# Attention scores in pairs of 64-row matmuls, with rotated keys in PSUM and the values projected ahead

## The diff under test

Queries and keys of the two heads now share one tile, one head on partitions 0 to 63 and the other on 64 to 127. A score step is four pairs of matmuls with 64 rows each: key by query, key remainder by query, key by query remainder, and a row of ones by the negative maximum. The maximum is taken for both heads in one reduction. The rotated key or query is built in PSUM: VectorE multiplies by the cosine and adds, GpSimd multiplies by the sine. The values of all heads are projected before the first unit, with tokens on the partitions, and their bias goes through the output weights once. Probability sums are kept in two accumulators, one of VectorE and one of GpSimd, which TensorE adds. The sums are turned into columns of a 128 by 8 tile by DMA, inverted there, stored to DRAM and spread back, except in the last unit.

```diff
-ITEM = [("k", 0), ("q", 0), ("k", 1), ("v", 0), ("v", 1)]
-ITEM_AT = [-5, -3, -1, 0, 2]
-TILES_AT = {2: 3, 3: 3, 4: 3, 5: 3, 6: 4}
+ITEM = [("q", 0), ("k", 0), ("k", 1)]
+ITEM_AT = [-16, -14, -11]
+RAW_AFTER, TERM_AFTER, ADD_AFTER, LOW_AFTER = 1, 3, 4, 5
+PAIRS_FROM, NEG_AT, TURN_AT = -9, -2, -1
+FIRST_SUM, DVE_SUMS = 2, {7: 5}
+POOL_SUMS = {4: 3, 6: 4, 7: 6, 9: 7}
+DEN_AT, DEN_COPY_AT, BACK_AT, STORE_AT, SPREAD_AT, NORM_AT = 11, 12, 14, 14, 15, 19
+V_GROUPS, V_BANKS = 2 * KB, 3
+V_FROM, V_STEP = -13, 4
...
         @block.gpsimd
+            def sin_term(U, j):
+                q = ITEMS * U + j
+                pool.wait_ge(swapped[q % 2], 16 * 4 * (q // 2 + 1))
+                nc.gpsimd.tensor_tensor(t[:, q % 2, 1, :], t[:, q % 2, 1, :], rope[:, 1, half_cols(ITEM[j][1])],
+                                        ALU.mult).then_inc(sin_done, 1)
...
         @block.scalar
+                nc.scalar.activation(dst[:, cols], turned[:], ACT.Copy).then_inc(hi_done, 1)
...
         @block.vector
+            def cos_term(U, j):
...
+                nc.vector.tensor_tensor(turned[:], t[:, q % 2, 0, :], rope[:, 0, half_cols(ITEM[j][1])], ALU.mult).then_inc(cos_done, 1)
+            def add_terms(U, j):
...
+                nc.vector.tensor_tensor(turned[:], turned[:], t[:, q % 2, 1, :], ALU.add).then_inc(add_done, 1)
+            def low_part(U, j):
...
+                nc.vector.tensor_tensor(lo[:, cols], turned[:], hi[:, cols].bitcast(F32), ALU.subtract).then_inc(lo_done, 1)
+            def pair_max(U, n):
...
+                nc.vector.tensor_reduce(mx[:, qt, :, kh], max_out(U, n)[:], AX.X, ALU.max).then_inc(max_read, 1)
+            def first_sum(U):
...
+                nc.vector.tensor_tensor(acc_d[:, U % 2, :, :], slot(U, 0), slot(U, 1), ALU.add).then_inc(sum_dve, 1)
+            def back(U):
...
+                nc.vector.reciprocal(den_col[:], den_col[:]).then_inc(back_done, 1)
...
         @block.tensor
+            def project_values(v):
...
+                nc.tensor.matmul(out, x_hi[:, toks], wv_hi[:, dims], start=True, stop=False)
+                nc.tensor.matmul(out, x_lo[:, toks], wv_hi[:, dims], start=False, stop=False)
+                nc.tensor.matmul(out, x_hi[:, toks], wv_lo[:, dims], start=False, stop=True).then_inc(v_done, 1)
+            def max_scores(U, n):
...
+                for i in range(2):
+                    last = nc.tensor.matmul(max_out(U, n)[:, i, :], q_hi[U % Q_RING][MINE[i], qt * P:(qt + 1) * P],
+                                            k_hi[U % 2][MINE[i], half_cols(kh)], start=True, stop=True)
...
             def scores(g):
+                for i in range(2):
+                    nc.tensor.matmul(st[:, i, :], k_hi[par][MINE[i], keys], qh[MINE[i], :], start=True, stop=False)
+                for i in range(2):
+                    nc.tensor.matmul(st[:, i, :], k_lo[par][MINE[i], keys], qh[MINE[i], :], start=False, stop=False)
+                for i in range(2):
+                    nc.tensor.matmul(st[:, i, :], k_hi[par][MINE[i], keys], ql[MINE[i], :], start=False, stop=False)
...
-                    nc.tensor.matmul(st[:, i, :], k1[U % 2, i][:, rows], q1[U % 2, i][:], start=True, stop=False)
-                    last = nc.tensor.matmul(st[:, i, :], k2[U % 2, i][:, rows], q2[U % 2, i][:], start=False, stop=True)
+                    last = nc.tensor.matmul(st[:, i, :], one_row[MINE[i], :], neg_row[par][MINE[i], :], start=False, stop=True)
...
             def denominators(U):
+                terms = [acc_p, acc_d[:, U % 2, :, :]] + ([slot(U, KB - 1)] if last_unit else [])
+                for n, term in enumerate(terms):
+                    for i in range(2):
+                        last = nc.tensor.matmul(misc[i * HD:(i + 1) * HD, :], ones[:], term[:, i, :],
+                                                start=(n == 0), stop=(n == len(terms) - 1))
...
             for g in range(FIRST, LAST):
                 if main_at(g) is not None:
                     scores(g)
+                if pair_at(g) is not None:
+                    max_scores(*pair_at(g))
+                if unit_at(g, TURN_AT) is not None:
+                    turn_max(unit_at(g, TURN_AT))
...
+                if main_at(g - 1) is not None:
+                    values(g - 1)
+                if back_at(g, DEN_AT) is not None:
+                    denominators(back_at(g, DEN_AT))
                 if item_at(g) is not None:
                     project(*item_at(g))
...
+                for v in v_at(g):
+                    project_values(v)
```

More of the change, by code:

```diff
@@ L621, in attention_stage @@
         st = ps("st", [P, 2, BANK])
[L622 to L627, removed]
+        max_ps = ps("max", [P, 2, BANK])
+        o_ps, misc, proj, turned = ps("o_ps", [P, BANK]), ps("misc", [P, BANK]), ps("proj", [P, BANK]), ps("turned", [P, BANK])
+        out_ps = [max_ps[:, 0, :], max_ps[:, 1, :], proj[:], turned[:]]
+        v_ps = [st[:, 0, :], st[:, 1, :], o_ps[:]]
         x_hi, x_lo = sb("x_hi", [P, SEQ], F32R), sb("x_lo", [P, SEQ], F32R)
@@ L636, in attention_stage @@
         wo = sb("wo", [P, UNITS, P])
[L637 to L647, removed]
@@ L648, in attention_stage @@
-        vp = [sb(f"vp{i}", [P, KB, P]) for i in range(2)]
-        m = sb("m", [P, 2, BANK])
+        w_raw = sb("w_raw", [P, 2, 2 * P])
+        w_hi, w_lo = sb("w_hi", [P, 2, 2 * P], F32R), sb("w_lo", [P, 2, 2 * P], F32R)
+        k_hi, k_lo = ([sb(f"k_{h}{par}", [P, SEQ], F32R) for par in range(2)] for h in ("hi", "lo"))
+        q_hi, q_lo = ([sb(f"q_{h}{i}", [P, OWN], F32R) for i in range(Q_RING)] for h in ("hi", "lo"))
+        neg_row = [sb(f"neg_row{par}", [P, OWN], F32R) for par in range(2)]
@@ L683, in item_at, with pair_at @@
                 U, s = divmod(g - at, KB)
-                if s == 0 and 0 <= U + 1 < UNITS:
-                    return U + 1, j
-            return None
[L688 to L694, removed]
+                if s == 0 and 0 <= U < UNITS:
+                    return U, j
+            return None
+        def pair_at(g):
+            U, n = divmod(g - PAIRS_FROM, PAIRS_MAX)
+            return (U, n) if 0 <= U < UNITS else None
         def unit_at(g, at):
@@ L744, in low_parts, with back_at @@
[L744 to L753, removed]
+        def back_at(g, at):
+            U = unit_at(g, at)
+            return U if U is not None and U < UNITS - 1 else None
@@ new lines, in v_at, with wait_read @@
+        def v_at(g):
+            first = V_STEP * (g - V_FROM)
+            return range(first, first + V_STEP) if 0 <= first < V_GROUPS else []
+        v_on_dve = lambda v: v % 2
+        dve_sums = lambda U: LAST_DVE_SUMS if U == UNITS - 1 else DVE_SUMS
+        pool_sums = lambda U: LAST_POOL_SUMS if U == UNITS - 1 else POOL_SUMS
+        PER_DVE, PER_POOL = 1 + len(DVE_SUMS), len(POOL_SUMS)
+        def wait_read(eng, U, kb):
+            if kb < 2:
+                eng.wait_ge(sum_dve, PER_DVE * U + 1)
+            elif kb in dve_sums(U).values():
+                eng.wait_ge(sum_dve, PER_DVE * U + 2 + list(dve_sums(U).values()).index(kb))
+            else:
+                eng.wait_ge(sum_pool, PER_POOL * U + 1 + list(pool_sums(U).values()).index(max(kb, 3)))
@@ L755, in attention_stage, with max_out @@
+        slot = lambda U, kb: p[:, (KB * U + kb) % RING, :, :]
+        half_cols = lambda half: slice(half * BANK, (half + 1) * BANK)
+        def max_out(U, n):
+            return st if U == 0 and n % 2 else max_ps
         block = ctx.enter_context(nc.Block())
@@ L779, in swap, with turn_den, store_back, spread_back @@
                     sp.dma_start(t[low, q % 2, 1, :], t[top, q % 2, 0, :]).then_inc(swapped[q % 2], 16)
-            for g in range(FIRST, LAST):
[L782 to L785, removed]
+            def turn_den(U):
+                sp.wait_ge(den_copied, U + 1)
+                wait(sp, back_done, U)
+                for i in range(2):
+                    row = den[i * HD:i * HD + 1, :].rearrange("o (q c) -> o q c", q=P)
+                    sp.dma_start(den_col[:, i, :], row).then_inc(den_turned, 16)
+            def store_back(U):
+                sp.wait_ge(back_done, U + 1)
+                sp.dma_start(rden_dram[U].rearrange("i (q c) -> q i c", q=P), den_col[:]).then_inc(rden_stored, 16)
+            def spread_back(U):
+                sp.wait_ge(rden_stored, 16 * (U + 1))
+                wait(sp, norm_done, U)
+                for i in range(2):
+                    sp.dma_start(rden[i * HD:(i + 1) * HD, :], rden_dram[U, i].partition_broadcast(HD)).then_inc(rden_in, 16)
+            for g in range(FIRST, LAST):
+                if unit_at(g, LOAD_AT) is not None and unit_at(g, LOAD_AT) >= 2:
+                    load(unit_at(g, LOAD_AT))
+                if item_at(g - RAW_AFTER) is not None:
+                    swap(*item_at(g - RAW_AFTER))
+                if back_at(g, DEN_COPY_AT) is not None:
+                    turn_den(back_at(g, DEN_COPY_AT))
```

(207 more changed lines are left out.)

336 lines of the change are left out of this document (137 added, 199 removed).

## The computation

```python
# x: (4, 1024, 128); 16 heads of 64; all in float32
x = x + 0.5 * ffn(layernorm(x))          # 64 experts, 8 per token, and a shared one
qkv = (layernorm(x) @ qkv_w + qkv_b).reshape(B, S, 3, 16, 64)
q, k, v = ...                            # each (B, 16, S, 64)
q, k = rope(q), rope(k)                  # r0 = t0*cos - t1*sin; r1 = t1*cos + t0*sin
attn = softmax(q @ k.T / 8)
x = x + (attn @ v).reshape(B, S, 1024) @ out_w + out_b
x = x + 0.5 * ffn(layernorm(x))
```

## Baseline

| what | us |
| --- | --- |
| time, median of three runs | 580.84 (580.44 to 581.92) |
| profiled execution, time / span | 581.01 / 579.2 |
| first projection of the attention, start | 187.7 |
| first score matmul / last values matmul, start to end | 223.3 / 471.6 |
| stretch 250 to 430 us, VectorE busy | 157.4 of 180 |
| the same, TensorE busy / ScalarE / GpSimd | 156.3 / 124.5 / 127.5 |
| granted clock in that stretch | 1.00, and 0.91 in three of nine windows |
| exponential, 128 x 1024 out of PSUM, mean | 1.027 |
| GpSimd sum of probabilities, 128 x 1024, mean | 2.52 |
| three projection matmuls of 512 columns, start to start | 0.70 |

### Profiler output for the unedited kernel

One profiled execution on the slowest core, in us unless ns is written; L12 is line 12 of the kernel. 1 busy time (PEld: TensorE's weight loads), 2 busy tenths in 40 slices (PEclk: granted clock), 3 DMA queues, 4 the chain that ended last, 5 costly groups with the idle time before them and its releaser, 6 DMA issues. The chain is left out here.

```text
span 579.2 us, 6778 instructions; the slowest of 8 cores (570.0 to 579.2 us)
## 1 busy us (share of the span) xinstructions
PE 481.9 (83%) x1954; PEld 315.5 (54%) x1954; DVE 429.5 (74%) x689; ACT 344.0 (59%) x557; POOL 329.8 (57%) x227
## 2 busy tenths in 40 slices
PE   1849999999993368898979878898979973889996
PEld 1537888888872244544535444444434531668884
DVE  4688777777776487878897979898896453876663
ACT  3835666666554547685856748585753323757773
POOL 1563566566546322777766756776775441526664
PEclk9977999999997668999998989999998995979999
DMA  5117867764505211111111010100100004079960
GB/s 170 41 27 171 192 172 174 166 168 118 134 5 141 69 36 33 45 25 32 38 32 38 14 37 19 36 19 19 37 1 0 1 0 144 28 155 263 220 131 19
DMA packets 27061, 45.88 MB, mean 79 GB/s; under 512 B 5328, under 2 KB 16592, under 8 KB 26896
## 3 DMA queue, kind: packets, MB, share of 16 engines
q1 hardware_dynamic: 27024, 45.45, 32.3%
HBM read 38.48 MB, written 0.66 MB: 68 GB/s over the span
## 5 line engine op out<-in xcount | busy, mean ns | idle before, releaser
L250 POOL TENSOR_TENSOR ffn_h_lo<-ffn_h,ffn_h_hi 128x512 fp32r<-128x512 f32 x71 | 91.8, 1293 | 81.7 <-ACT ffn_h_hi L314 81.7
L722 POOL TENSOR_TENSOR attn_acc<-attn_acc,attn_p 128x1024 f32<-128x1024 f32 (+1 forms) x48 | 116.0, 2417 | 12.9 <-ACT attn_p L886 8.6
L886 ACT ACTIVATE attn_p<-attn_st 128x1024 f32<-128x1024 f32 x64 | 65.7, 1027 | 73.9 <-PE attn_st L1082 71.3
L953 DVE TENSOR_REDUCE attn_mx<-attn_max 128x1 f32<-128x512 f32 x128 | 83.9, 686 | 29.0 <-PE attn_max L1053 28.1
L389 DVE TENSOR_TENSOR ffn_sgc<-ffn_bank,ffn_cw_wide 128x512 f32<-128x512 f32 x82 | 56.7, 692 | 43.7 <-ACT ffn_bank L324 41.7
L324 ACT ACTIVATE ffn_bank<-ffn_bank 128x512 f32<-128x512 f32 x82 | 47.7, 582 | 58.8 <-PE ffn_bank L478 58.8
L476 PE MATMUL ffn_bank<-ffn_x_hi,ffn_w_hi 128*128 128x512 f32 x192 | 77.0, 401 | 3.3 <-ACT ffn_up_sb L327 3.2
L477 PE MATMUL ffn_bank<-ffn_x_hi,w_lo 128*128 128x512 f32 x192 | 76.0, 396 | 0.0
L478 PE MATMUL ffn_bank<-ffn_x_lo,ffn_w_hi 128*128 128x512 f32 x192 | 75.2, 392 | 0.0
L1093 PE MATMUL attn_o_ps<-attn_p,attn_vp 128*64 128x512 f32 x256 | 70.6, 630 | 5.1 <-issue 5.0
L810 POOL TENSOR_TENSOR attn_r<-attn_t 128x512 f32<-128x512 f32 x24 | 34.1, 1419 | 69.9 <-DVE attn_t L947 69.9
(11 more groups left out here) (160 smaller groups left out, 872.7 us busy)
## 6 DMA issues: line engine op xcount, KB each, us to landing
ffn_cw_wide<-routing SPq DMA_DIRECT2D x82, 256.0 KB, 4.6
ffn_raw<-in_w_pairs SPq DMA_DIRECT2D x64, 192.0 KB, 6.1
attn_t<-attn_t SPq DMA_DIRECT2D x96, 64.0 KB, 2.0
attn_w_raw<-in_w_attn SPq DMA_DIRECT2D x8, 192.0 KB, 2.7
attn_rope<-in_rope SPq DMA_DIRECT2D x1, 1024.0 KB, 7.0
x_sb<-in_x SPq DMA_DIRECT2D x1, 512.0 KB, 4.9
attn_wo<-in_wo SPq DMA_DIRECT2D x1, 512.0 KB, 7.1
ffn_sh_raw<-in_w_shared SPq DMA_DIRECT2D x2, 192.0 KB, 5.8
```

The costliest lines, as they stand in the source:

```text
L250: nc.gpsimd.tensor_tensor(h_lo[:, k % H_RING, :], h[:, k % H_RING, :], h_hi[:, k % H_RING, :].bitcast(F32), ALU.subtract).then_inc(lo_done, 1)
L722: ns.tensor_tensor(acc[:, heads, :], first, p[:, g % RING, heads, :], ALU.add).then_inc(done, 1)
L886: nc.scalar.activation(p[:, g % RING, :, :], st[:], ACT.Exp, scale=HD ** -0.5).then_inc(exp_done, 1)
L953: nc.vector.tensor_reduce(mx[:, i, qt, kh:kh + 1], max_ps[n % 2][:], AX.X, ALU.max).then_inc(max_read, 1)
```

## Measured

New time over old: 0.921, so faster.

The changed kernel takes 534.69 us (534.05 to 535.58, four runs), beside 580.64 us for the kernel before. The ratio is 0.921, with a 95% interval of 0.919 to 0.923: 46 us less.

A forecast was written before the change was run, and what follows sets the result against it. VectorE was taken to bound the units before, TensorE after, at 26 us a unit: 5 us saved a unit, 40 in all, against 4 us added at the start and 1 at the end, giving 546 us, range 530 to 584.

The forecast's parts named there:

- VectorE is what it waits on: Units between first and last, before the change: about 31 us each, with VectorE busy 157 of 180 us, as the bound.
- the price of a remainder: VectorE before the change: four key remainders of 1,443 ns and two query remainders of 1,756 ns a unit, 5.8 + 3.5 us.
- an allowance of 3 us a unit: VectorE after the change: 20 us a unit, and up to 23 where it meets GpSimd.
- about 0.7 us for a remainder out of PSUM: VectorE after the change: each remainder taken once, from PSUM on all 128 partitions, at about 0.7 us.
- 20 to 23 us of VectorE a unit: Units after the change: VectorE terms 9.7 + 2.1 + 4.2 + 2.6 + 1.5 = 20 us, up to 23 meeting GpSimd.
- 64-row halves run side by side: Score matmuls: 64-row halves overlap as 64-column halves do, so four pairs cost what four full matmuls cost, 1.10 us a step.
- The feared outcome: Score matmuls: halves run in turn, adding 9 us of TensorE a unit; 34 us a unit, kernel 605 us; slower given 0.13.
- the allowance for interleaving: TensorE's unit after the change: its work sums to 24.6 us, raised to 26 us for imperfect interleaving.
- The smaller terms: Outside the units: 4 us added for projecting all heads' values ahead of the first unit, and 1 us at the end.

## Afterwards

### Why the direction was right and the time 11 us too high

**The main cause of the 46 us.** In the kernel before, VectorE's remainders read both operands from SBUF, while GpSimd added probabilities there (it is busy for 168 of the 248 us), and one remainder of 64 by 512 took 1.44 us (keys) or 1.76 us (queries) on average. The maxima stood behind them, and TensorE waited 19.7 us for the maxima and then ran some microseconds at the lower clock. The change puts the rotated tile in PSUM, where additions and remainders take 0.67 to 0.69 us whatever GpSimd does, and halves the number of remainders and maxima. TensorE's idle time in the units falls from 29 to 3 us, which is 26 of the 53 us that the units lost. Two runs show this cause: with the rotated tile placed in SBUF and nothing else changed, the new kernel takes 566.9 us, which gives 32 us of the 46 back; and the kernel before, with GpSimd summing one head in place of two, takes 551.3 us, 29 us less, and its wait for the maxima is 0.3 us. The other 27 us are less work for TensorE in the units (219 to 192 us, part of it by the clock), mainly maxima (34.1 to 19.0 us) and values projected ahead; no run takes these apart.

**"VectorE is what it waits on", with its busy time as the bound.** The engine was right, the reason was not. If busy time were the measure, halving what each maximum reads (34 us less VectorE work) should have given 25 to 32 us; it gave 12. Halving the values matmuls, about 20 us of TensorE's work, gave 8. The prediction took 1,443 ns as the price of a remainder and did not ask why half of the partitions cost twice the time. GpSimd stood in it only as an allowance of 3 us a unit for the kernel after. That the change removed the very thing that made the remainders long was luck, as far as the prediction's reasons go: about 0.7 us for a remainder out of PSUM, for which it gave no row, was right (0.686), and so were 20 to 23 us of VectorE a unit (101.5 us busy in the 125 us from 250 to 375 us, which is 20.1 us of 24.7).

**64-row halves run side by side.** The prediction argued this from 64-column halves, and it was right: a pair costs 0.23 us, as one matmul of 128 rows does. With all scores on one half a pair costs 0.47 us and the units take 58 us more, which would use up the whole gain. The Trainium skill, in TensorEngine Tiling (Array Packing), section Key Properties, states that different tiles can execute weight loads and matmuls in parallel; the 0.23 us of a pair agree. The feared outcome, halves one after the other, was put at 34 us a unit and 605 us; the run with all scores on one half shows 252.5 / 8 = 31.6 us a unit, but it leaves the pairs of maxima on both halves.

**The step that missed: the allowance for interleaving.** The prediction added TensorE's work up to 24.6 us a unit and made it 26 "with imperfect interleaving". The sum was right, 24.6 against 24.7 us between equal instructions of two following units. The allowance of 1.4 us on top was not needed, since TensorE waits 2.9 us in all eight units together. Over eight units, 26 against the mean of 195.1 / 8 = 24.4 is 13 us, more than the whole error. The smaller terms were also too high, 4 us for the start (2.3) and 1 us for the end (0.8). Against these 15 us stand the 4 us that the second feed-forward layer took longer (99.1 after 95.3), which the prediction put at nothing without a reason; so the error of 11 us is in part two misses that cancel.

### What to carry to other kernels

A mean that is too long for its shape is a question, not a price: look on the timeline at what the neighbour engine does at that moment. VectorE and GpSimd, busy for 81% and 68% of the units before (200.7 and 168.3 of 248.3 us), still held up TensorE, as one stretched the other's instruction and a short one that TensorE waited for was queued behind it. Before an instruction is made shorter, see whether an operand in PSUM frees it from the neighbour.

### What the runs showed of the hardware

A two-operand instruction of VectorE with both operands in SBUF (128 by 512) took 0.68 us beside an idle GpSimd and 2.51 to 2.66 us beside a GpSimd sum that had begun before it; the recorded duration holds the wait, so that it counts as busy. With one operand in PSUM the means were 0.685 to 0.687 us, in the changed kernel, beside the same sums. The Trainium skill, in SBUF — State Buffer, section SBUF: two separate sides, states that these two engines share one pair of ports as an exclusive lock, which a VectorE instruction with two SBUF inputs also takes against a GpSimd instruction that reads SBUF; the timelines agree, as the stretched instructions end 0.5 us after GpSimd's.

Matmuls on different 64-row halves need not be neighbours. With four of one head ahead of four of the other the kernel took 536.4 us, 1.7 us more than in pairs, and the second head's matmuls were recorded together with the first's.
